# Reordering TensorE, ScalarE and VectorE inside the scan steps of a decoder layer

**Trace summary.** How to read it: one execution, slowest core, us unless ns; L and a number is a source line. 1 busy time by engine, 2 the same in 40 slices (tenths; PEclk the granted TensorE clock), 3 DMA queues, 4 the chain that set the end, 5 groups by cost and what they waited for, 6 DMA issues and landing times. The chain is left out here.

```text
span 499.8 us, 5428 instructions
## 1 busy us (share of the span) xinstructions
PE 352.4 (71%) x1703; PEld 210.5 (42%) x1703; DVE 267.8 (54%) x455; ACT 203.3 (41%) x467; POOL 223.1 (45%) x187
## 2 busy tenths in 40 slices
PE   5980657695777957589575760219999999999900
PEld 3430523362443724347243340215666666666500
DVE  4126465769856798776987637551222222222246
ACT  2268478665546655574555600012222222222100
POOL 2031156777744967467674654030333333333111
PEclk9995689878566865868758655557999999999965
DMA  6004000125101331015210432910111111111052
GB/s 185 0 23 67 21 22 22 43 56 176 41 24 42 105 128 42 23 43 157 53 43 22 158 117 73 326 27 18 42 43 52 47 49 43 42 43 47 28 179 85
DMA packets 29438, 34.46 MB, mean 69 GB/s; under 512 B 4058, under 2 KB 23810, under 8 KB 29410
## 3 DMA queue, kind: packets, MB, share of 16 engines
q1 hardware_dynamic: 27202, 28.07, 18.3%
q0 software_dynamic: 2208, 6.03, 4.0%
HBM read 28.92 MB, written 5.18 MB: 68 GB/s over the span
## 5 line engine op out<-in xcount | busy, mean ns | idle before, releaser
L462 POOL TENSOR_TENSOR experts<-experts,c_rows 128x1024 f32<-128x1024 f32 x32 | 75.3, 2353 | 77.7 <-DVE experts L833 77.6
L1355 PE MATMUL psS<-experts,delta 128*128 x184 | 89.0, 608 | 0.5 <-ACT delta L729 0.5
L833 DVE TENSOR_TENSOR_SCAN experts<-experts,psD 128x512 f32<-128x512 f32 x64 | 74.3, 1202 | 0.0
L1197 PE MATMUL psT<-ident,probs_at 128*128 128x128 f32 x192 | 42.7, 362 | 31.8 <-ACT probT L644 24.3
L516 POOL DMA_INDIRECT z_out<-delta,row_out x23 | 22.8, 991 | 91.1 <-ACT delta L743 91.1
L604 ACT ACTIVATE experts<-delta,A_sb 128x255 f32<-128x255 f32 x128 | 55.0, 526 | 2.2 <-DVE du L808 2.2
L1018 DVE COPY u_sb<-psD 128x512 f32<-128x512 f32 x23 | 15.9, 692 | 68.7 <-PE psD L1365 68.7
L644 ACT COPY probT<-psT 128x512 f32<-128x512 f32 x48 | 28.3, 590 | 55.3 <-PE psT L1197 54.7
L473 POOL TENSOR_TENSOR y_sb<-y_sb,experts 128x512 f32<-128x512 f32 x32 | 42.0, 1311 | 14.4 <-ACT y_sb L592 11.9
L1197 PEld LDWEIGHTS psT<-ident,probs_at 128*128 128x128 f32 x192 | 28.9, 183 | 44.4 <-ACT probT L644 34.3
L1355 PEld LDWEIGHTS psS<-experts,delta 128*128 128x128 f32 x184 | 34.0, 196 | 25.5 <-issue 24.4
(11 more groups left out here) (204 smaller groups left out, 569.2 us busy)
## 6 DMA issues: line engine op xcount, KB each, us to landing
c_rows<-c_dram SPq DMA_DIRECT2D x32, 256.0 KB, 3.4
experts<-in_L_ffn_w_gate_dram SPq DMA_DIRECT2D x8, 512.0 KB, 5.9
experts<-in_L_ffn_w_up_dram SPq DMA_DIRECT2D x8, 512.0 KB, 6.9
experts<-in_L_ffn_w_down_dram SPq DMA_DIRECT2D x8, 512.0 KB, 8.1
x_in<-in_x_dram SPq DMA_DIRECT2D x4, 256.0 KB, 4.6
x_rows<-x_sb SPq DMA_DIRECT2D x4, 256.0 KB, 2.2
probs_at<-z_out SPq DMA_DIRECT2D x4, 256.0 KB, 4.0
c_rows<-z_out SPq DMA_DIRECT2D x4, 256.0 KB, 4.9
```

The lines of the kernel that those rows point to most:

```text
L462: pool.tensor_tensor(states[:, g % ST], states[:, g % ST], c_rows[:, g % CR].rearrange("p n (o s) -> p n o s", o=1).broadcast_to([P, 2, HA ...
L833: dve.tensor_tensor_scan(states[:, g % ST, n].rearrange("p h s -> p (h s)"), dA[:, g % DA, n].rearrange("p h s -> p (h s)"), psD[:, n, :], ...
L1197: ins = pe.transpose(psT[:, r * P:(r + 1) * P], probs_q[:, (GH * G + r) % PR, j * P:(j + 1) * P], ident[:])
L1355: ins = pe.matmul(psS[:, bank, :], xgT[:, s % 2, k, :], gate_up_of(bass.ds(e, 1), i)[:, k, :], start=(k == 0), stop=(k == FC - 1))
```

**Starting point.**

| what | value |
|---|---|
| median of 3 runs | 496.99 us (496.67 to 505.37) |
| the profiled execution | 501.5 us, its span 499.8 us |
| TensorE busy | 352.4 us, 71% |
| VectorE busy | 267.8 us, 54% |
| ScalarE busy | 203.3 us, 41% |
| GpSimd busy | 223.1 us, 45% |
| the 64 scans (L833) | 74.3 us, 1202 ns each, the first at 45.1 and the last at 301.9 us |

**Reference program.**

```python
x = layernorm(x + attention(x, Wq, Wk, Wv, Wo))       # causal, 16 heads of 16; x is 4 x 256 x 256, float32
x = layernorm(x + ssm(ctx_1024, x, ...))              # selective scan, 16 states; x is the gate z
x = layernorm(x + experts(x, w_router, ...))          # 8 experts, top 2, inner size 512

# ssm, for each of 256 channels and 16 states n, along the 256 positions t
state = state * exp(delta_t * A) + delta_t * u_t * B_t
y_t   = sum_n state_n * C_t
out   = (y + D * u) * silu(z)
```

**Patch.** On TensorE, steps 0 to 3 keep their order. In step 4 the two broadcasts of B stand between the transposes of the probabilities instead of ahead of the step, and the transposes of the next x move there from step 5. In steps 5 to 7 the projections of Q, K and V are cut in two halves with both broadcasts between them, and the turn back, the x2 transposes, the routing and the transposes of o go ahead of the broadcasts. On ScalarE copies of transposed probabilities and exponentials alternate, the copy of o follows the last exponential, and the copy of the transposed x moves to step 4. On VectorE the gated addition of step 3 goes ahead of the maxima.

```diff
 ScalarE
-                    if 1 <= m <= 4:
-                        take_probT(G - 1, 0)
-                        take_probT(G - 1, 1)
-                    if m < GROUPS:
-                        exponentials(G, 0)
-                    if 1 <= m <= 4:
-                        take_probT(G - 1, 2)
-                    if m < GROUPS:
-                        exponentials(G, 1)
-                        exponentials(G, 2)
+                    for r in range(GH):
+                        if 1 <= m <= 4 and r < 3:
+                            take_probT(G - 1, r)
+                        if m < GROUPS:
+                            exponentials(G, r)
                     if 1 <= m <= 4:
                         take_o(G - 1)
-                    if m < GROUPS:
-                        exponentials(G, 3)
                     if m == 0 and f >= 0:
                         half_tanh(f)
-                    elif m == 5:
-                        if f >= 0:
-                            take_x2T(f)
-                        if b + 1 < B:
-                            take_xT(b + 1)
+                    elif m == 4 and b + 1 < B:
+                        take_xT(b + 1)
+                        if b >= 1:
+                            skip(b + 1)
+                    elif m == 5 and f >= 0:
+                        take_x2T(f)
...
-                    elif m == 4 and 1 <= b < B - 1:
-                        skip(b + 1)
 VectorE
+                    if m == 3 and f >= 0:
+                        add_gated(f)
                     if m < GROUPS:
                         maxima(GROUPS * b + m)
...
-                    elif m == 3 and f >= 0:
-                        add_gated(f)
 TensorE
-            def project_qk(b, i, bank, done):
-                pe.wait_ge(xT_rdy, b + 1)
-                for c in range(FC):
-                    for k in range(FC):
-                        ins = pe.matmul(bank[:, c * S:(c + 1) * S], wT[:, i, k, c * P:(c + 1) * P], xT[:, k, :],
-                                        start=(k == 0), stop=(k == FC - 1))
-                ins.then_inc(done, 1)
+            def project_qk(b, i, c, bank, done):
+                if c == 0:
+                    pe.wait_ge(xT_rdy, b + 1)
+                for k in range(FC):
+                    ins = pe.matmul(bank[:, c * S:(c + 1) * S], wT[:, i, k, c * P:(c + 1) * P], xT[:, k, :],
+                                    start=(k == 0), stop=(k == FC - 1))
+                if c == FC - 1:
+                    ins.then_inc(done, 1)
...
                     if m < GROUPS:
-                        scores(GROUPS * b + m)
-                    if g + 1 < STEPS:
-                        if g + 1 == BH * NP:
-                            pe.wait_ge(bc_rdy, 2)
-                        broadcast_b(g + 1)
+                        scores(G)
+                    if m < GROUPS:
+                        broadcast_b(g + 1, 0)
+                        broadcast_b(g + 1, 1)
                     if 2 <= m <= 5:
-                        turn_back(GROUPS * b + m - 2)
+                        turn_back(G - 2)
                     if 1 <= m <= 4:
-                        attend(GROUPS * b + m - 1)
-                    if m == 2 and f >= 0:
-                        transpose_gated(f)
+                        transpose_probs(G - 1, 0)
+                        if m == 4:
+                            broadcast_b(g + 1, 0)
+                        transpose_probs(G - 1, 1)
+                        if m == 4:
+                            broadcast_b(g + 1, 1)
+                            if more:
+                                pe.wait_ge(prob_rdy, GROUPS * GH * (b + 1))
+                                transpose_x(b + 1)
+                        transpose_probs(G - 1, 2)
+                        weigh_values(G - 1)
+                        if m == 2 and f >= 0:
+                            transpose_gated(f)
                     elif m == 5:
                         if f >= 0:
                             transpose_x2(f)
-                        if b + 1 < B:
-                            pe.wait_ge(prob_rdy, GROUPS * GH * (b + 1))
-                            transpose_x(b + 1)
-                            project_qk(b + 1, 0, psS[:, 1, :], q_ps)
+                        if more:
+                            project_qk(b + 1, 0, 0, psS[:, 1, :], q_ps)
+                        broadcast_b(g + 1, 0)
+                        broadcast_b(g + 1, 1)
+                        if more:
+                            project_qk(b + 1, 0, 1, psS[:, 1, :], q_ps)
                     elif m == 6:
+                        if more:
+                            project_qk(b + 1, 1, 0, psS[:, 2, :], k_ps)
                         if f >= 0:
                             route(f)
                         transpose_o(b)
-                        if b + 1 < B:
-                            project_qk(b + 1, 1, psS[:, 2, :], k_ps)
+                        broadcast_b(g + 1, 0)
+                        broadcast_b(g + 1, 1)
+                        if more:
+                            project_qk(b + 1, 1, 1, psS[:, 2, :], k_ps)
                         project_out(b)
-                    elif m == 7 and b + 1 < B:
-                        project_v(b + 1, psS[:, 3, :])
+                    elif m == 7 and more:
+                        project_v(b + 1, 0, psS[:, 3, :])
+                        broadcast_b(g + 1, 0)
+                        broadcast_b(g + 1, 1)
+                        project_v(b + 1, 1, psS[:, 3, :])
```

More of the change, by code:

```diff
@@ L1151, in broadcast_b @@
-            def broadcast_b(g):
-                b, m = divmod(g, NP)
[L1153 to L1157, removed]
+            def project_qk(b, i, c, bank, done):
[6 more added lines that the diff above has]
+                    ins.then_inc(done, 1)
@@ new lines, in project_v, with broadcast_b @@
+            def project_v(b, q, bank):
+                for k in range(FC):
+                    ins = pe.matmul(bank[:, q * HID:(q + 1) * HID], xT[:, k, q * P:(q + 1) * P], wT[:, 2, k, :],
+                                    start=(k == 0), stop=(k == FC - 1))
+                if q == QC - 1:
+                    ins.then_inc(v_ps, 1)
+            def broadcast_b(g, n):
+                b, m = divmod(g, NP)
+                if g == BH * NP:
+                    pe.wait_ge(bc_rdy, 2)
+                if g > 0:
+                    pe.wait_ge(scanned, 2 * (g - 1) + n + 1)
+                pe.matmul(halves(psD[:, n, :]), pick(2 * m + n), wide(bc_parts[:, b * S:(b + 1) * S]).broadcast_to(
+                    [3 * BC, HALVES, S]), start=True, stop=True).then_inc(b_ps, 1)
@@ L1210, in weigh_values @@
                 ins.then_inc(pv_ps, 1)
[L1212 to L1215, removed]
             def turn_back(G):
@@ L1273, in _ @@
             pe.wait_ge(wT_rdy, 4)
-            broadcast_b(0)
+            for n in range(2):
+                broadcast_b(0, n)
             pe.wait_ge(dt_rdy, 2)
@@ L1278, in _ @@
             transpose_x(0)
-            project_qk(0, 0, psO, q_ps)
-            project_qk(0, 1, psT, k_ps)
+            for c in range(FC):
+                project_qk(0, 0, c, psO, q_ps)
+            for c in range(FC):
+                project_qk(0, 1, c, psT, k_ps)
             pe.wait_ge(q_rdy, 2)
-            project_v(0, psO)
+            for q in range(QC):
+                project_v(0, q, psO)
             for b in range(B):
@@ L1287, in _ @@
                     g = NP * b + m
+                    G = GROUPS * b + m
+                    more = b + 1 < B
                     if m < GROUPS:
-                        scores(GROUPS * b + m)
-                    if g + 1 < STEPS:
-                        if g + 1 == BH * NP:
-                            pe.wait_ge(bc_rdy, 2)
-                        broadcast_b(g + 1)
+                        scores(G)
+                    if m < GROUPS:
+                        broadcast_b(g + 1, 0)
+                        broadcast_b(g + 1, 1)
                     if 2 <= m <= 5:
-                        turn_back(GROUPS * b + m - 2)
+                        turn_back(G - 2)
                     if 1 <= m <= 4:
-                        attend(GROUPS * b + m - 1)
-                    if m == 2 and f >= 0:
-                        transpose_gated(f)
+                        transpose_probs(G - 1, 0)
[11 more added lines that the diff above has]
+                            transpose_gated(f)
                     elif m == 5:
```

**Forecast.** The prediction took VectorE to be mostly busy in the scan stage, with only its waits to be won. Gains of 23 us and costs of 10 summed to -13 us, from 497 to 484 us, range 476 to 493.

**Outcome.** Run time went down by 4.3%.

The changed kernel takes 476.03 us (median; 471.68 to 477.11) beside 501.08 us of the kernel before on the same chip: a ratio of 0.9565, 95% interval 0.9463 to 0.9666. In a later comparison it took 475.68 us, ratio 0.9597 (0.9483 to 0.9711). So the gain is 4.0 to 4.35% of about 497 us, 20 to 22 us; the two profiled executions, 501.5 and 471.68 us, lie further apart than that.

What follows compares the result with a forecast made beforehand.

Steps and rivals of the forecast that it cites:

- the alternation on ScalarE: ScalarE uses idle times ahead of probT copies for exponentials, so scores come perhaps 1 us earlier: 3 us gained in all.
- the waits of VectorE in the scan stage are what can be won: From 90 to 305 us VectorE is mostly busy; its waits can be won, the largest 16.6 and 16.5 us.
- The gated addition ahead of the maxima: Step 3, batches 1 to 3: it fills VectorE's 3.20 us wait for scores, frees psT earlier; 2 us a batch, 6 gained.
- The turn back freed from the broadcast in steps 4 and 5: Turn back no longer stands behind a broadcast waiting for the scan: half of VectorE's 16.6 us wait, 8 us gained.
- The routing ahead of the broadcast: Step 6: routing goes ahead of the broadcast, so most of the 7.7 us wait for logits goes: 6 us gained.
- The cost of later broadcasts: Step 5: broadcasts behind x2 transposes and half a projection; VectorE waits for B 2 us in four batches, 8 us lost.
- The copy of o behind the last exponential: On ScalarE, the copy of o now stands behind the last exponential: 2 us lost in all.
- The strongest way to the other side: Broadcasts late in steps 4 to 6, about 2 us in twelve steps, earlier scores winning little: about 503 us; no chance given.

**Why the prediction was right in direction and too small in size.**

The main cause of the measured gain, from about 497 to 476 us, is the reordering on ScalarE, with the earlier gated addition on VectorE second. With these two alone, and TensorE's order left as it was, the kernel took 479.06 us, a ratio of 0.9559 where the whole change has 0.9565. ScalarE's alternation alone took 487.51 us (0.9705), the gated addition alone 493.77 us (0.9874), and TensorE's new order alone 496.75 us beside 493.58 to 499.54 of the kernel before.

The forecast was 484 us in a range of 476 to 493, the sum of 23 us gained and 10 lost. The time, 476.03 us, lies 0.03 us inside the range, and a repeat gave 475.68, so that the range held is luck. The gain, 20 to 22 us by the ratios, was over one and a half times the forecast 13, and the term that was mis-sized is the alternation on ScalarE.

- That the waits of VectorE in the scan stage are what can be won was right: in the two profiles they fell from 50.3 to 17.5 us, and 28.4 of the 29.9 us between the two spans lie between the first and the last scan.
- The gated addition ahead of the maxima, put at 6 us: right. Alone it brought 1.3% (interval 0.2 to 2.4%), some 6 us; taken out of the changed kernel it cost 7.6 us. It fills the wait for scores and frees the bank psT: alone it took the wait for scores from 16.5 to 4.7 us; with it put back, TensorE waited 2.31 us for psT in step 3, and VectorE 3.00 instead of 1.00 us ahead of the normalisation of step 4.
- The alternation on ScalarE, put at 3 us: this step failed. Alone it brought 3%, some 14 us; taken out of the changed kernel it cost 9.0 us. I had counted 1 us in each of three batches. The order itself saved 0.91 us (2.75 to 1.84 from the third copy to the last exponential) in two steps of each batch, 5.5 us, as copies, transposes, scores and exponentials wait for one another from step to step. The term also left out TensorE's clock: steps 2 and 3 of these batches shrank from 18.0 to 20.0 us to about 15, 11.1 us in all, and the other 5.6 us lie where the same instructions of TensorE ran faster, at a granted clock of 0.83 to 0.84 in these steps instead of 0.59 to 0.78.
- The turn back freed from the broadcast in steps 4 and 5, put at 8 us for TensorE's order: wrong as to the cause. The wait ahead of the normalisation fell from 16.6 to 9.3 us with TensorE's order untouched, and TensorE's order took off another 5.1. The gated addition did it: with it alone the wait was 9.4 us, with ScalarE's order alone 16.3.
- The routing ahead of the broadcast, put at 6 us: the wait was removed as forecast. The wait for logits in three batches was 7.7 us, stayed at 7.2 without TensorE's order and is gone with it.
- The cost of later broadcasts, put at 8 us for four batches: VectorE waits 5.7 us for B (1.5 before), in six waits, none of them in the last batch, which has no projections to stand behind. With whole projections ahead of the broadcasts it is 12.5 us.
- The copy of o behind the last exponential, put at 2 us lost: no run tried it by itself; ScalarE's new order, which holds it, gained in every pairing.
- What the sum missed on TensorE's side: its order took 11 us off steps 5 to 7 (72.2 to 61.2) but gave 4 back in the steps ahead of them (162.2 to 166.1), one such place being step 4 of batch 0, 6.20 instead of 4.73 us, where VectorE waits 1.15 us for the second row of B. Of the 7.2 us that remain in the profiles the median times show 3.0 (479.06 against 476.03), and the intervals of the two ratios overlap: what TensorE's order adds on top is between nothing and those 7 us, and stays open.
- The strongest way to the other side, late broadcasts in steps 4 to 6 with little won by earlier scores, 503 us: it did not come, though TensorE's order alone gained nothing.

On the chip itself, the Trainium skill (page "Perfetto Trace Analysis", section "Tensor Engine Instruction (MATMUL, LD_WEIGHTS)") says that ScalarE executes strictly first in, first out. The trace agrees: in the kernel before, in step 3 of batch 2, exponentials whose maxima were done stood for 1.20 us behind a copy that waited for TensorE.

**What to carry to other kernels.**

In a ring of engines that hand tiles to one another, look for ready work that stands behind a waiting instruction in an engine that runs in program order; moving it ahead there was worth 14 us, a reorder of the engine with most work nearly nothing by itself. Price such a move by every step in which its gap recurs (here 0.91 us in two steps of each batch), not by one gap a batch, and ask what it does to TensorE's clock, which here gave about as much again. When a change has several parts, measure each alone as well as undone: here TensorE's part gained nothing alone and about 3 us on top of the others, although most of the edited lines are its own.

**What the runs showed of the hardware that was not expected.**

The granted clock of TensorE decides microseconds here, and it is not the same in equal stretches of one kernel. With the gated addition alone, steps 2 and 3 ran the same instructions in 14.81 us at a mean granted clock of 0.94 in batch 2 and in 18.35 us at 0.60 in batch 3; a group of four transposes took 0.60 to 0.66 us where the clock stood at 1.00 (192 to 199 us, batch 2) and 1.06 to 1.12 us where it stood at 0.50, the lower of the two levels, 1.2 GHz (249 to 256 us, batch 3). So ScalarE's order was paid twice in steps 2 and 3 of three batches, with 5.5 us in itself and 5.6 us where TensorE ran faster. That the higher clock comes of the shorter waits is likely, as it was 0.82 or more there in all six profiles with this order, but it is not shown. The Trainium skill (page "TensorE: Matmul & The Clock Gate", section "What's actually happening") says that a gate sets this clock by how busy TensorE has been; the trace agrees in part: stretches with less waiting had the higher clock (0.84 with ScalarE's order against 0.59 and 0.78 before), but batches 2 and 3 of one kernel differ and no row says why.
